# First cross attention: moving constant products and one normalised copy within the engines' queues

**Trace summary.** One profiled execution on the slowest core, in us unless ns is written; L12 is line 12 of the kernel. 1 busy time (PEld: TensorE's weight loads), 2 busy tenths in 40 slices (PEclk: granted clock), 3 DMA queues, 4 the chain that ended last, 5 costly groups with the idle time before them and its releaser, 6 DMA issues.

```text
span 107.6 us, 2613 instructions
## 1 busy us (share of the span) xinstructions
PE 100.2 (93%) x980; PEld 83.9 (78%) x980; DVE 68.3 (63%) x218; ACT 50.2 (47%) x135; POOL 13.7 (13%) x41
## 2 busy tenths in 40 slices
PE   6999999999999999999999896989898979999991
PEld 6847786778699999999988554555686758999990
DVE  0414447695765966657765779798986495585562
ACT  5104432458564544244673579595910450752210
POOL 2600205202130200003122110101003000200000
PEclk9999999999999999999999999999999999999999
DMA  2999999999999800000000000000000000000000
GB/s 52 315 391 398 367 371 420 419 413 435 430 435 407 345 24 3 0 0 6 0 0 3 0 0 0 6 0 0 0 6 0 0 0 6 0 0 0 6 0 24
DMA packets 3771, 14.22 MB, mean 132 GB/s; under 512 B 552, under 2 KB 1328, under 8 KB 2992
## 3 DMA queue, kind: packets, MB, share of 16 engines
q1 hardware_dynamic: 3760, 14.06, 33.3%
HBM read 13.99 MB, written 0.07 MB: 131 GB/s over the span
## 4 chain that ended last, share of the span: by engine, by line
PE 77%; DVE 14%; ACT 3%; issue 2%; POOL 1%; DVEq 0%; POOLq 0%
PE PS L1003 72%; DVE nmx L691 7%; PE PS L1332 3%; POOL rs L349 1%; DVE ctxN L701 1%; PE PS L1197 1%; DVE ex L513 1%; ACT xe L948 1%; DVE mx L511 1%; PE PS L1117 1%; DVE st L406 1%; DVE ctxT L701 1%; ACT vb L864 1%; PE PS L1409 0%; ACT ex L979 0%
## 5 line engine op out<-in xcount | busy, mean ns | idle before, releaser
L1003 PE MATMUL PS<-yT,wab 128*128 128x128 f32 x120 | 14.8, 276 | 0.0
L941 ACT ACTIVATE sa<-PS,head 128x128 f32<-128x128 f32 x32 | 9.3, 368 | 11.1 <-PE PS L1003 11.1
L1003 PEld LDWEIGHTS PS<-yT,wab 128*128 128x128 f32 x120 | 14.0, 192 | 0.1
L948 ACT ACTIVATE xe<-PS,nmx 128x512 f32<-128x512 f32 x16 | 10.8, 687 | 4.2 <-DVE nmx L691 4.2
L1332 PEld LDWEIGHTS PS<-head,xe 128*128 128x128 f32 x64 | 6.7, 140 | 6.9 <-ACT xe L948 5.4
L1332 PE MATMUL PS<-head,xe 128*128 128x128 f32 x64 | 10.0, 283 | 2.1 <-ACT xe L948 1.0
L691 DVE TENSOR_REDUCE nmx<-PS 128x1 f32<-128x512 f32 x16 | 9.9, 684 | 2.3 <-PE PS L1003 2.3
L619 DVE SCALAR_TENSOR_TENSOR hT<-PS,head,sa 128x128 f32<-128x128 f32 x28 | 8.0, 344 | 3.5 <-ACT sa L941 1.8
L1003 PE MATMUL PS<-blank 128*128 128x128 f32 (+2 forms) x42 | 8.3, 341 | 1.0 <-POOL blank L336 1.0
L1003 PE MATMUL PS<-wdn,hT 128*128 128x128 f32 x64 | 8.4, 277 | 0.0
L349 POOL TENSOR_TENSOR rs<-mv,half 128x1 f32<-128x1 f32 x7 | 4.1, 586 | 33.1 <-DVE mv L408 30.7
(11 more groups left out here) (250 smaller groups left out, 189.0 us busy)
## 6 DMA issues: line engine op xcount, KB each, us to landing
wab<-in_wab SPq DMA_DIRECT2D x4, 1024.0 KB, 14.1
wgu<-in_wgu SPq DMA_DIRECT2D x1, 2304.0 KB, 24.2
wdn<-in_wdn SPq DMA_DIRECT2D x4, 512.0 KB, 14.9
wdo<-in_wdo SPq DMA_DIRECT2D x1, 1152.0 KB, 26.5
ctxN<-in_ctxN SPq DMA_DIRECT2D x2, 512.0 KB, 5.9
ctxT<-in_early SPq DMA_DIRECT2D x1, 512.0 KB, 4.2
ctxT<-in_early SPq DMA_DIRECT2D x2, 256.0 KB, 4.5
w<-in_w SPq DMA_DIRECT2D x1, 512.0 KB, 6.4
```

Source lines behind the costliest of these rows:

```text
L941: a.activation(sa[:, n % 4], PS[:, ab_banks(e, f)[0], f * P:(f + 1) * P], ACT.Silu, bias=cv(C_B1A + n)).then_inc(s["sa"], 1)
L948: a.activation(xe[:, n % 3], PS[:, s_bank(n), :], ACT.Exp, bias=nmx[:, n:n + 1], accum_out=smx[:, n:n + 1]).then_inc(s["xe"], 1)
L1003: return t.matmul(o, lhsT, rhs, start=start, stop=stop, skip_group_check=True)
```

**Starting point.**

- time, median of 3 runs: 109.31 us (109.25 to 109.66)
- the profiled execution's own time: 109.5 us
- its span in the profile: 107.6 us
- TensorE products busy: 100.2 us, 93% of the span
- VectorE / ScalarE / GpSimd busy: 68.3 / 50.2 / 13.7 us
- granted TensorE clock: 0.999 of full speed
- chain that ended last: TensorE 77%, VectorE 14%, ScalarE 3%

**Computes.**

```python
Q_char = _linear(char_emb, Wq_c, bq_c)          # char_emb: the normalised state
K_sub = _linear(subword_emb, Wk_s, bk_s)        # subword_emb: the context
V_sub = _linear(subword_emb, Wv_s, bv_s)
scores = jnp.einsum('bqh,bkh->bqk', Q_char, K_sub) * scale
char2sub = jnp.einsum('bqk,bkh->bqh', jax.nn.softmax(scores, axis=-1), V_sub)
Q_sub = _linear(subword_emb, Wq_s, bq_s)
K_char = _linear(char_emb, Wk_c, bk_c)
V_char = _linear(char_emb, Wv_c, bv_c)
scores2 = jnp.einsum('bqh,bkh->bqk', Q_sub, K_char) * scale
sub2char = jnp.einsum('bqk,bkh->bqh', jax.nn.softmax(scores2, axis=-1), V_char)
sub2char = _interp_linear(sub2char, L_char)     # 512 rows to 32
gate_in = jnp.concatenate([char2sub, sub2char], axis=-1)
gate = jax.nn.sigmoid(jnp.einsum('blh,oh->blo', gate_in, Wg) + bg)
return gate * char2sub + (1 - gate) * sub2char  # added to x
```

**Patch.** In TensorE's program the constant product of B leaves its place between the scores, and the product with `x0d` its place ahead of the pooled product; both now stand behind the turn of `pcN`. The constants of the second scores move behind the first half of the transposition, the constant product of the gate behind that for `vcg`. At the end the products with `paBD` come ahead of those with `pcT`, and the gate ahead of E and B. The normalised copy `pcN` goes from VectorE to ScalarE, where the copies are reordered.

```diff
--- before.py
+++ after.py
@@ -462,11 +462,7 @@
             v.reciprocal(m0[:, 5:6], m0[:, 4:5]).then_inc(s["r0"], 1)
             v.wait_ge(s["e2"], 2)
             v.reciprocal(m2[:, 4:6], m2[:, 2:4]).then_inc(s["v_step"], 1)
-            step()
-            v.wait_ge(s["r0"], 1)
-            v.wait_ge(s["pc_mm"], 1)
-            v.tensor_scalar(pcN[:], PS[:, 0, 0:P], m0[:, 5:6], None, ALU.mult).then_inc(s["pcN"], 1)
-            v.wait_ge(s["v_step"], steps[0])
+            v.wait_ge(s["v_step"], step())
             v.tensor_scalar(p2[:], e2[:, 0], m2[:, 4:5], None, ALU.mult).then_inc(s["v_step"], 1)
             v.wait_ge(s["v_step"], step())
             v.scalar_tensor_tensor(pa[:], e2[:, 1], m2[:, 5:6], p2[:], ALU.mult, ALU.add).then_inc(s["v_step"], 1)
@@ -880,17 +876,20 @@
             for h in range(2):
                 part = slice(h * NCTX // 2, (h + 1) * NCTX // 2)
                 a.activation(e0[:, part], PS[:, 0, part], ACT.Exp, bias=m0[:, 1:2], accum_out=m0[:, 2 + h:3 + h]).then_inc(s["e0"], 1)
+            a.wait_ge(s["hg_mm"], 1)
+            a.activation(w0[:, W_H:W_G + 1], PS[:, 3, 0:2 * P].rearrange("p (w d) -> p w d", w=2), ACT.Copy).then_inc(s["hg"], 1)
             a.wait_ge(s["p0_turned"], 2)
             a.activation(p0T[:, 2:4, :], PS[:, 4, 0:2 * P].rearrange("p (c k) -> p c k", c=2), ACT.Copy).then_inc(s["p0T_second"], 1)
             a.wait_ge(s["s2"], 1)
             for r in range(2):
                 a.activation(e2[:, r], s2[:, r], ACT.Exp, scale=SC0, accum_out=m2[:, 2 + r:3 + r]).then_inc(s["e2"], 1)
-            a.wait_ge(s["hg_mm"], 1)
-            a.activation(w0[:, W_H:W_G + 1], PS[:, 3, 0:2 * P].rearrange("p (w d) -> p w d", w=2), ACT.Copy).then_inc(s["hg"], 1)
+            a.wait_ge(s["r0"], 1)
+            a.wait_ge(s["pc_mm"], 1)
+            a.activation(pcN[:], PS[:, 0, 0:P], ACT.Copy, scale=m0[:, 5:6]).then_inc(s["pcN"], 1)
+            a.wait_ge(s["vcg_mm"], 1)
+            a.activation(vcg[:], PS[:, 3, 0:2 * P].rearrange("p (w d) -> p w d", w=2), ACT.Copy).then_inc(s["vcg"], 1)
             a.wait_ge(s["pc_turned"], 1)
             a.activation(pcT[:], PS[:, 4, 0:P], ACT.Copy).then_inc(s["pcT"], 1)
-            a.wait_ge(s["vcg_mm"], 1)
-            a.activation(vcg[:], PS[:, 3, 0:2 * P].rearrange("p (w d) -> p w d", w=2), ACT.Copy).then_inc(s["vcg"], 1)
             a.wait_ge(s["g_mm"], 1)
             a.activation(th[:], PS[:, G_BANK, 0:P], ACT.Tanh, scale=0.5).then_inc(s["th"], 1)
             bg_out(0)
@@ -1092,7 +1091,6 @@
             mix(E_BANK, for_all(bvd[:, 1:2]), ident, start=True)
             t.wait_ge(s["qpT"], 1)
             scores0(0)
-            mix(B_BANK, for_all(bvd[:, 0:1]), ident, start=True)
             scores0(1)
             scores0(2).then_inc(s["s0_mm"], 1)
             mm(PS[:, 5, 2 * P:2 * P + 1], yT[:], mqk[:, P:P + 1], stop=False)
@@ -1105,11 +1103,7 @@
             mm(PS[:, 3, P:2 * P], w0[:, W_VS], w0[:, W_GC]).then_inc(s["hg_mm"], 1)
             t.wait_ge(s["mkq"], 1)
             mm(PS[:, 4, 0:P], mkq[:, 0:P], yT[:], start=False).then_inc(s["kq_mm"], 1)
-            t.wait_ge(s["qbk"], 1)
-            mm(PS[:, 5, 0:2 * L], for_all(cv(C_BQS)), for_all(cv(C_BKC), 2 * L), stop=False)
-            for b in range(B):
-                mm(PS[b * L:(b + 1) * L, 5, 0:2 * L].rearrange("p (r s) -> p r s", r=2), for_all(mkq[:, P:P + 1], L),
-                   yT[:, b * L:(b + 1) * L].unsqueeze(1).broadcast_to([P, 2, L]), start=False, stop=False)
+
             def turn0(h):
 
                 t.wait_ge(s["e0"], h + 1)
@@ -1117,7 +1111,12 @@
                     last = t.transpose(PS[:, 6 - 2 * h, (c % 2) * P:(c % 2 + 1) * P], e0[:, c * P:(c + 1) * P], ident)
                 last.then_inc(s["p0_turned"], 1)
 
+            t.wait_ge(s["qbk"], 1)
+            mm(PS[:, 5, 0:2 * L], for_all(cv(C_BQS)), for_all(cv(C_BKC), 2 * L), stop=False)
             turn0(0)
+            for b in range(B):
+                mm(PS[b * L:(b + 1) * L, 5, 0:2 * L].rearrange("p (r s) -> p r s", r=2), for_all(mkq[:, P:P + 1], L),
+                   yT[:, b * L:(b + 1) * L].unsqueeze(1).broadcast_to([P, 2, L]), start=False, stop=False)
             t.wait_ge(s["kqT"], 1)
             near = ctxT[:].rearrange("c (b i r) -> c r b i", b=B, r=R)
             for r in range(2):
@@ -1125,8 +1124,6 @@
                     last = mm(PS[b * L:(b + 1) * L, 5, r * L:(r + 1) * L], near[:, LO + r, b], kqT[:, b * L:(b + 1) * L], start=False)
             last.then_inc(s["s2_mm"], 1)
             turn0(1)
-            t.wait_ge(s["bvd"], 3)
-            mix(B_BANK, ident, x0d[:])
             for c in range(KC):
                 if c == 0:
                     t.wait_ge(s["ctxN0_in"], 16)
@@ -1138,23 +1135,26 @@
                     last = mm(PS[b * L:(b + 1) * L, 0, 0:D], p0T[:, c, b * L:(b + 1) * L], ctxN[:, c * B + b],
                               start=(c == 0), stop=(c == KC - 1))
             last.then_inc(s["pc_mm"], 1)
-            gate(for_all(cv(C_BVS)), w0[:, W_GC])
             t.wait_ge(s["w0t_in"], 16)
             t.wait_ge(s["hg"], 1)
             mm(PS[:, 3, 0:2 * P].rearrange("p (w d) -> p w d", w=2), yT[:], w0[:, W_VCT:W_H + 1]).then_inc(s["vcg_mm"], 1)
+            gate(for_all(cv(C_BVS)), w0[:, W_GC])
             t.wait_ge(s["pcN"], 1)
             t.transpose(PS[:, 4, 0:P], pcN[:], ident).then_inc(s["pc_turned"], 1)
             gate(for_all(cv(C_BVC)), w0[:, W_GS])
-            t.wait_ge(s["pcT"], 1)
-            gate(pcT[:], w0[:, W_G])
-            t.wait_ge(s["negated"], 2)
-            mix(E_BANK, pcT[:], w0[:, W_NEG])
-            mix(B_BANK, pcT[:], w0[:, W_VST])
+            mix(B_BANK, for_all(bvd[:, 0:1]), ident, start=True)
+            t.wait_ge(s["bvd"], 3)
+            mix(B_BANK, ident, x0d[:])
             t.wait_ge(s["paBD"], 1)
             t.wait_ge(s["vcg"], 1)
-            gate(paBD[:], vcg[:, 1]).then_inc(s["g_mm"], 1)
-            mix(E_BANK, paBD[:], vcg[:, 0]).then_inc(s["e_mm"], 1)
-            mix(B_BANK, paBD[:], vcg[:, 0]).then_inc(s["b_mm"], 1)
+            gate(paBD[:], vcg[:, 1])
+            t.wait_ge(s["pcT"], 1)
+            gate(pcT[:], w0[:, W_G]).then_inc(s["g_mm"], 1)
+            mix(E_BANK, paBD[:], vcg[:, 0])
+            t.wait_ge(s["negated"], 2)
+            mix(E_BANK, pcT[:], w0[:, W_NEG]).then_inc(s["e_mm"], 1)
+            mix(B_BANK, paBD[:], vcg[:, 0])
+            mix(B_BANK, pcT[:], w0[:, W_VST]).then_inc(s["b_mm"], 1)
             bg(PIECES["g"])
             t.wait_ge(s["blank16"], 1)
             zero(K_BANK[0])
```

**After the run.** New time over old: 0.990, so faster.

| | before | after |
|---|---|---|
| time, median | 109.40 us (109.25 to 109.66) | 108.53 us (108.41 to 108.67) |
| span of the profiled execution | 107.6 us | 106.6 us |
| its own time | 109.5 us | 108.41 us |
| new state of the first layer starts | 16.39 us | 15.36 us |

The ratio is 0.990 with a 95% interval of 0.9875 to 0.9925, so the kernel is about 1.0% faster (the medians of the table alone differ by 0.87 us, a ratio of 0.992, inside that interval). The work is the same (980 product instructions in both; an f32 product is two of them); the first layer's state is ready 1.03 us earlier, and that shift stays to the end: the third layer's state starts at 53.8 instead of 54.8, the last sum at 104.31 instead of 105.33.

A forecast was written before the change was run, and what follows sets the result against it. TensorE was taken to bound the stretch from 5.4 to 16 us; a product stream ending 0.35 to 0.7 us earlier plus 0.2 at the gate gave 0.55 to 0.9, likeliest 0.75, hence 108.55 us, range 108.15 to 109.15.

The forecast's parts named there:

- only work moved into a gap of TensorE can be won: 5.4 to 16 us: gain is work moved from ahead of a critical product into a gap, longest visible 0.33 us.
- its slot of 0.41 us: Between the score products: the constant block product holds the next ones back from 7.22 to 7.63, 0.41 us.
- the path ahead of the pooled product: Without the constant and residual (0.42 us) products, the pooled product starts up to 0.8 us earlier if the exponentials keep pace.
- the early transposition: Second scores' constants move behind the first transposition, which helps, unsized; as a risk, it could stall for its exponential.
- The gate first: End of the stretch: tanh comes ahead, state follows the last block product; 0.2 of 0.49 us won.
- six products ahead of the tanh: End of the stretch before: the gate's tanh started only at 15.76, behind six products issued from 14.56 on.
- The 0.33 us wait for the turned copy pcT: Gap before the first product on pcT: 0.33 us of the two moved products fit in; the rest costs some tenths.
- The product stream: TensorE's products up to the end of the stretch: they end 0.35 to 0.7 us earlier.
- the copy on ScalarE: Strongest risk: three copies in one row on ScalarE make pcT late and TensorE wait longer, contributing to 109.9 us.
- one chain behind the state: Rest of the kernel: one chain behind x, so the shift of 0.55 to 0.9 us should reach the end.

**Why the prediction was right in time, and where its steps missed.**

The forecast was 108.55 us, and the kernel takes 108.53 (ratio to before 0.990, interval 0.9875 to 0.9925). That the time agrees so well is in part luck. The forecast took a gain of 0.55 to 0.9 us, likeliest 0.75, off the 109.31 us of the kernel before; the traces show the new state 1.03 us earlier, above that range (the medians of this set differ by 0.87), and the kernel before ran at 109.40 us in this set and at 109.60 and 109.64 in the two later ones. Several terms missed, some too small and some too large, and their errors partly cancel.

**The main cause: the four batches' scores run side by side, now that no full-width product stands between them.** The forecast held that only work moved into a gap of TensorE can be won, and gave the constant product between the scores its slot of 0.41 us. In the traces the score block, from the first score product to the first product behind the scores, went from 2.39 to 1.07 us. Each batch's scores fill one strip of 32 columns of the array, and batches whose products follow each other directly overlap: two batches took 0.98 to 0.99 us, four 1.07, and a last batch that had to wait for its context still took 0.98 from its own weight load. The full-width product made two blocks of 0.99 out of one of 1.07, and took 0.41 itself. As the scores began later (below), the first product behind them started 0.61 us earlier (8.01 instead of 8.62). With only that product moved ahead of the scores in the kernel before, where it still precedes the softmax, the block fell to 1.56 us and the time to 0.9945 of before; with only that product put back between the scores of the kernel after, the block was 2.39 again and the ratio 0.9966. By these two ratios that is some 0.6 of the 1.0%, with intervals of 0.2 to 0.4 either way. The step of the forecast that failed is that a moved product saves its own slot.

The Trainium skill, in "TensorE: Matmul & The Clock Gate", section "Measured speedup vs the span model", gives 2.38 times for three 32-column products of 512 columns packed side by side. The traces agree in kind: four batches took 1.07 us, and if one alone takes the 0.98 of a last batch, that is an estimated 4 x 0.98 / 1.07 = 3.7 times.

**A term that the forecast did not have: the scores began later.** In the profiled execution of after they start at 6.94 instead of 6.23 us, behind the same instructions, and this took 0.71 of the 1.32 us back. The change hardly explains it: TensorE's program is the same up to there, and five other kernels with that same program started their scores between 5.88 and 6.87. It costs little now, since an earlier start meets the context still in transfer: in the execution that started at 5.88, TensorE waited 0.35 and 0.55 us for context, and the next product came at 8.04, against 8.01 in the one that started at 6.94. Of the six kernels with the scores back to back, five waited for the last part of the context in their profiled execution, all but the kernel after itself: there the transfer is now the limit.

**Over-sized: the path ahead of the pooled product.** The product on the doubled state was read as 0.42 us ahead of the pooled product (the product of the exponentials with the context), and the pooled product as starting up to 0.8 us earlier without it and the one between the scores. It started 1.15 us earlier (11.00 instead of 12.15), yet the part of this behind the scores was worth little. With this product and the constant product of B both put back there, the pooled product started 0.48 us later, counted from the first product behind the scores (3.47 against 2.99), the new state only 0.08 us (7.43 against 7.35 us), and the time did not move (ratio 0.9899). The pooled product starts earlier without them, but then waits 0.23 us for the second half of its weights, and the two products cost their time behind it.

**Not sized: the early transposition.** The forecast said that moving the constants of the second scores helps. The four narrow ones put back alone cost 0.31 us up to the new state (7.66 against 7.35); by the times it is half of the gain (ratio 0.9948), with wide intervals. It fits the same cause: the narrow constants and the narrow second scores stand together, and the full-width transposition no longer parts them, which saves two changes between narrow and full-width products; its second half starts 2.63 instead of 2.94 us behind the scores. How much of this is overlap and how much the changes themselves was not shown. The Trainium skill, in "TensorEngine Tiling (Array Packing)", section "Key Properties", says that changing the tiling mode drains TensorE; the trace agrees, with 0.17 us of idle time ahead of the narrow loads that follow the transposition's second half in the kernel after (at 11.00 us): from that half to the narrow load it took 0.36 us (10.64 to 11.00), from the same half to a full-width load in the kernel before 0.17 (11.56 to 11.73).

**Held in kind, over-sized: the end.** The gate first was to win 0.2 us of the 0.49 between TensorE's next work and the new state. That distance is now 15.36 - 14.98 = 0.38, so 0.11 was won; with the old order alone the state came 0.13 us later. The forecast also put six products ahead of the tanh. Its row counts instructions, two to a product, and the tanh waited for the fourth product, the gate's on paBD: it started 0.53 us behind that product's weight load (15.76 - 15.23), as it does now behind the second (14.40 - 13.87). The state now waits for the last block product. The 0.33 us wait for the turned copy pcT is gone, as forecast: constants fill it. The product stream ends 0.92 us earlier (14.98 instead of 15.90), where the forecast had 0.35 to 0.7.

**Risk that turned to gain: the copy on ScalarE.** The forecast feared a queue there, with pcT late and 109.9 us. With the copy put back on VectorE alone, it delays the second softmax's factors, and the state comes 0.20 us later (7.55 against 7.35; ratio to the kernel before 0.9922).

These parts are measured one at a time and overlap, so they don't add up: together they and the 0.19 us that the constant product costs at the end make 7.77 to 7.35, 0.42 us. The new order of the other ScalarE copies and the moved constant of the gate were not put back alone, so what they add is open. That the rest of the kernel is one chain behind the state held: -1.03 us at 15.36, -1.02 at the last sum.

**What to carry to other kernels.**

Keep products that fill only a strip of the array together: a full-width product in their midst costs its slot and the overlap of all that it parts (2.39 us instead of 1.07 here). To judge such a place, compare the sum of the durations with the busy time (eight of 0.6 us in 1.1 us overlap twice as deep as in 2.1 us). And size a moved product by what waits next: two products ahead of the pooled product held it back by 0.48 us, and moving them behind it was worth 0.08.

**What the runs showed of the hardware that was not expected.**

Two batches of scores (four instructions of 0.6 us) take 0.98 to 0.99 us to the next full-width product, four take 1.07; a last batch held up by its context takes 0.98 from its own weight load.

The pace of TensorE's products early in the kernel differs from one execution to the next at the same granted clock. By stretches (busy us and instructions of each engine, then granted clock, DMA share, GB/s), before and after:

```profile
5.36:6.24 0.88, 0.88 (x7) 0.75 (x7) 0.29 (x1) 0.00 (x0) 0.00 (x0) 1.00 1.01 360
```

```profile
5.36:6.24 0.88, 0.88 (x5) 0.88 (x5) 0.04 (x1) 0.00 (x0) 0.00 (x0) 1.00 1.06 375
```

The granted clock reads 1.00, the 2.4 GHz level, in both, and TensorE was busy throughout with the same program. Yet the weight loads of full-width products followed each other at 0.22 us before (5.36, 5.58, 5.80) and at 0.38 to 0.43 after (5.36, 5.74, 6.17), up to the scores. What sets the moment at which the pace rises was not tried and stays open.
